# Copying the accumulators of the second FFN product out of PSUM by ScalarE instead of VectorE, for second halves and the last row

### What is the reference?

```python
x = x + layernorm(attention(layernorm(x), w_qkv, w_proj))
# then, with hs = layernorm(x):
scores = einsum('bsd,d->bs', hs, w_router)
top_scores, top_idx = top_k(scores, k)                  # k = S / 2
selected = take_along_axis(hs, top_idx[:, :, None], axis=1)
h = gelu(einsum('bkd,df->bkf', selected, W1) + b1)
processed = einsum('bkf,fd->bkd', h, W2) + b2
update = sigmoid(top_scores)[:, :, None] * processed
x = x + layernorm(hs.at[top_idx].add(update))
```

### What does the change do?

F2 tiles of every second half (h = 1), and all F2 tiles of the last row, get the kind F2A: ScalarE copies them out with `activation(Identity)`, which adds the bias. The 24 other tiles stay with VectorE. 40 of 64 copies move. The order of the list and TensorE's work are as before; the counters that the others wait for follow the new owner.

```diff
-BY_ACT = ("Q", "P", "F1")
+BY_ACT = ("Q", "P", "F1", "F2A")
+
+
+def kind_of(it):
+
+    return "F2A" if it[0] == "F2" and (it[2] == 1 or it[1] == R - 1) else it[0]
...
         UIX[_whole] = len(UKIND)
-        UKIND.append(_it[0])
-        ACNT.append((ACNT[-1] if ACNT else 0) + (_it[0] in BY_ACT))
-        VCNT.append((VCNT[-1] if VCNT else 0) + (_it[0] not in BY_ACT))
+        UKIND.append(kind_of(_it))
+        ACNT.append((ACNT[-1] if ACNT else 0) + (kind_of(_it) in BY_ACT))
+        VCNT.append((VCNT[-1] if VCNT else 0) + (kind_of(_it) not in BY_ACT))
...
                 elif kind == "F2":
                     r, h, dt, k = it[1:]
-                    if k < 3:
+                    if k < 3 or kind_of(it) == "F2A":
                         continue
                     it = it[:4]
                     computed(e, it)
-                    if h == 1 and dt == 0:
-                        computed(e, ("U", r, 0, 3))
+                    if dt == 0 and r > 0:
+                        computed(e, ("U", r - 1, 1, 3))
                     e.tensor_scalar(out=utT[:, dt * 512:(dt + 1) * 512], in0=OV[BANK[it]],
                                     scalar1=b2c[:, dt:dt + 1], scalar2=None,
                                     op0=ALU.add).then_inc(sem["v_ov"], 1)
...
+                elif kind == "F2":
+                    r, h, dt, k = it[1:]
+                    if k < 3 or kind_of(it) != "F2A":
+                        continue
+                    it = it[:4]
+                    computed(e, it)
+                    if dt == 0:
+                        computed(e, ("U", r, 0, 3) if h else ("U", r - 1, 1, 3))
+                    e.activation(out=utT[:, dt * 512:(dt + 1) * 512], in_=OV[BANK[it]],
+                                 func=AF.Identity, bias=b2c[:, dt:dt + 1]).then_inc(sem["a_ov"], 1)
```

### Where does the old version spend its time?

One profiled execution on the slowest core, in us unless ns is written; L12 is line 12 of the kernel. 1 busy time (PEld: TensorE's weight loads), 2 busy tenths in 40 slices (PEclk: granted clock), 3 DMA queues, 4 the chain that ended last, 5 costly groups with the idle time before them and its releaser, 6 DMA issues.

```text
span 3182.0 us, 65825 instructions; the slowest of 8 cores (3124.5 to 3182.0 us)
## 1 busy us (share of the span) xinstructions
PE 2719.2 (85%) x22118; PEld 1377.9 (43%) x22118; DVE 1224.3 (38%) x2432; ACT 1643.8 (52%) x1928; POOL 884.1 (28%) x1437
## 2 busy tenths in 40 slices
PE   4878888877798899988798899988799888887995
PEld 2444444444344444444344455434344444433442
DVE  4445553455414333455333433354333322341222
ACT  3245678734447677433446777533356777521130
POOL 1224433332512211331422322231332211232211
PEclk9999999998899999999999999999999999998998
DMA  7678987644454555665575555665465645465663
GB/s 232 180 227 254 296 283 239 216 141 134 147 182 151 187 176 183 206 210 168 164 240 179 186 192 183 197 200 177 143 217 180 195 130 167 124 205 170 213 189 116
DMA packets 269520, 603.09 MB, mean 190 GB/s; under 512 B 31336, under 2 KB 89744, under 8 KB 269200
## 3 DMA queue, kind: packets, MB, share of 16 engines
q1 hardware_dynamic: 188368, 326.98, 35.4%
q0 software_dynamic: 80832, 271.90, 24.3%
HBM read 425.74 MB, written 173.02 MB: 188 GB/s over the span
## 4 chain that ended last, share of the span: by engine, by line
PE 59%; issue 11%; DMA 10%; DVE 7%; ACT 7%; POOL 3%; another core or an unknown queue 1%; DVEq 0%; ACTq 0%; POOLq 0%; SPq 0%
PE OV L810 10%; PE OV L752 10%; PE PS L658 7%; PE OV L769 6%; PE OV L737 6%; PE PV L685 5%; ACT attb L1205 5%; PE OV L798 4%; PE PV L798 4%; DVE st L832 3%; DMA y<-x2f,idr 3%; PE PV L810 2%; PE PS L668 2%; DMA xin<-x 2%; DMA x2f<-x_d,idr 2%
## 5 line engine op out<-in xcount | busy, mean ns | idle before, releaser
L1205 ACT ACTIVATE attb<-PS,cpool 128x1024 bf16<-128x1024 f32 (+3 forms) x1280 | 1187.3, 984 | 698.6 <-PE PS L668 375.6
L658 PE MATMUL PS<-qt,stage 64*128 64x512 bf16 (+3 forms) x2560 | 383.0, 357 | 138.1 <-ACT attb L1205 133.7
L685 PEld LDWEIGHTS PV<-stage,attb 128*128 128x128 bf16 x8704 | 351.8, 99 | 176.7 <-issue 71.9
L685 PE MATMUL PV<-stage,attb 128*128 128x65 bf16 x8704 | 380.7, 195 | 35.3 <-DVE aot L894 21.5
L810 PE MATMUL OV<-zg,stage 128*128 128x512 bf16 x1664 | 395.7, 387 | 9.9 <-ACT zg L1251 3.9
L752 PE MATMUL OV<-h1T,stage 128*128 128x512 bf16 x1136 | 281.1, 395 | 25.0 <-DVE g_ut L1016 13.4
L1269 POOL TENSOR_SCALAR lcol<-st 128x1 f32<-128x1 f32 x160 | 46.8, 292 | 866.1 <-DVE st L835 862.5
L737 PE MATMUL OV<-wv,h1T 128*128 128x512 bf16 x1024 | 249.0, 390 | 21.4 <-DVE vst L915 13.2
L769 PE MATMUL OV<-wpj,ao 128*128 128x512 bf16 x944 | 233.5, 394 | 32.7 <-ACT pf L1224 15.9
L752 PE MATMUL OV<-h1T,zg 128*128 128x512 bf16 x896 | 222.6, 398 | 32.5 <-DVE kqs L923 16.7
L810 PEld LDWEIGHTS OV<-zg,stage 128*128 128x128 bf16 x1664 | 155.8, 99 | 213.5 <-issue 55.2
(11 more groups left out here) (190 smaller groups left out, 3027.6 us busy)
## 6 DMA issues: line engine op xcount, KB each, us to landing
stage<-w_t SPq DMA_DIRECT2D x512, 256.0 KB
stage<-wqk_t SPq DMA_DIRECT2D x144, 256.0 KB
xin<-x POOLq DMA_DIRECT2D x60, 512.0 KB
xr<-x POOLq DMA_DIRECT2D x60, 512.0 KB
x_d<-xr POOLq DMA_DIRECT2D x60, 512.0 KB
y<-pf POOLq DMA_DIRECT2D x60, 512.0 KB
v_d<-vst POOLq DMA_DIRECT2D x32, 528.0 KB
stage<-v_d SPq DMA_DIRECT2D x32, 528.0 KB
```

Source lines behind the costliest of these rows:

```text
L658: mm = e.matmul(out=PS[s % 2][:, hh * 512 + n0:(hh + 1) * 512], lhsT=kt_[g % 2][hh * 64:hh * 64 + 64, kt * 128:(kt + 1) * 128], rhs=qt[g % ...
L685: mm = e.matmul(out=PVq[:, hh, q, 0:HD + 1], lhsT=attb[s % 4][:, hh * 512 + q * 128:hh * 512 + (q + 1) * 128], rhs=vt_[g % 2][:, (kt * 2 + ...
L1205: e.activation(out=attb[s % 4].rearrange("p (h q) -> p h q", h=2)[:, :, n0:512], in_=PS[s % 2].rearrange("p (h q) -> p h q", h=2)[:, :, n0 ...
```

### How fast was the old version?

| | value |
|---|---|
| time, median of 3 runs | 3180.95 us |
| profiled execution, own time | 3183.87 us |
| its span, slowest core | 3182.0 us |
| busy PE (TensorE matmul) | 2719.2 us, 85% |
| busy DVE (VectorE) | 1224.3 us, 38% |
| busy ACT (ScalarE) | 1643.8 us, 52% |
| busy POOL (GpSimd) | 884.1 us, 28% |
| chain that ended last | PE 59%, issue 11%, DMA 10%, DVE 7%, ACT 7% |

### What was predicted before the run?

The prediction took TensorE to bound the kernel where the change acts. From 3181 us it took off 12 us of bank waits and added 4 us for delayed exponentials: 3173 us, range 3156 to 3189 us.

### What happened to the run time?

The edit saved 1.1% of the run time.

In the first measurement three executions of the changed kernel took 3142 to 3148 us where the kernel before took 3180 to 3184 us: a ratio of 0.9888, 95% interval 0.9865 to 0.9910. Measured again beside the kernel before, in the last runs of this study, the ratio is 0.9908 (0.9872 to 0.9945). The change makes the kernel about 1% faster, 30 to 36 us, where 8 us were forecast.

What follows compares the result with a forecast made beforehand.

Steps and rivals of the forecast that it cites:

- The place and the direction: Stretches multiplying second halves: TensorE's waits for banks VectorE empties late, about 20 us in all, would shrink.
- the 24 copies behind the last attention step: Closing part of the kernel: moving these copies to ScalarE changes nothing, as both engines are mostly idle there.
- The waits won back: Stretches multiplying second halves: 12 of about 20 us of TensorE's waits for late-emptied banks would go.
- The 4 us given back: Attention stretches: 16 moved copies of 0.69 us hold up exponentials on ScalarE, a third felt, costing 4 us.
- The feared case: ScalarE's fixed order: copies wait behind projection copies held by their store, 16 at 1.5 us each, giving 3205 us.

### Why was the prediction too small: the half clock behind each wait was left out?

**Main cause.** TensorE waited in two places of the run for a PSUM bank that VectorE emptied late, because layer-norm and ranking work stood ahead of the copy in its fixed order. In the longest case VectorE began the copy 3.3 us after the product's end; ScalarE, whose exponentials were done by then, begins it after 0.1 us, and TensorE's wait falls from 4.4 to 1.1 us. With only the 16 copies among the attention steps moved, cores 0 to 3 were faster by 17.6 us (3138.1 to 3120.5 us), and the two attention blocks (query block 1 of rows 2 and 3) where five of the longest waits lay shrank from 162.8 and 154.5 us to 153.4 and 145.4 us. With the copies moved, but VectorE made to wait for the product and to work 0.75 us for each as before, the blocks took 154.7 and 145.3 us: what counts in them is when the bank comes free, and not VectorE's load.

**The place and the direction were right.** The prediction said that the gain would come from TensorE's waits for banks in the stretches where second halves are multiplied, and that the 24 copies behind the last attention step would change nothing. With only these 24 moved the ratio was 0.9972 (0.9934 to 1.0011) and cores 0 to 3 took 3139.6 us against 3138.1 us. For the mean of the cores this holds; for the slowest core see below.

**The waits won back were near the estimate.** 12 of 20 us were to go. On cores 0 to 3, over the whole run, TensorE's waits for this copy came to 22.9 us a core before and to 13.4 us after (12.0 for ScalarE, 1.4 for the VectorE copies that stayed): 9.5 us. In the two blocks alone all of TensorE's waits fell from 41.5 to 30.5 us, by 11.0 us.

**The step that failed: a wait was priced at its idle time.** The forecast took 12 us of idle time off, added 4 us for delayed exponentials, and put what TensorE's clock does around a wait at nothing. In the traces the granted clock is 0.50 around the long waits. Behind the wait of 4.4 us eight matmuls took 3.57 us instead of 1.89 us, at a granted clock of 0.50, the lower of the two levels (1.2 GHz). This wait cost 4.4 + 1.7 = 6.1 us; after the change 1.1 us is left of it. Added up over the records of the granted clock as length times missing share, the two blocks lost 12.4 us a core to the lower clock before and 4.7 us after. This term of 7.7 us was missing: 11.0 + 7.7 = 18.7 us against the 17.3 us by which the two blocks shrank (a record at half clock can reach into the idle time before it, so a little is counted twice). The Trainium skill, TensorE: Matmul & The Clock Gate, Part 1, says that the array's activity monitor grants either half or full clock, by how busy the array has been lately. Here every record below full speed says 0.5, and all eight waits of 3.4 us and more for this copy in the two blocks on cores 0 to 3 have such a record at them. With both terms put right the sum would be 3181 - 11 - 8 = 3162 us, still above the 3142 to 3148 us measured first and the 3153 us measured again; the rest is under what stays open.

**The 4 us given back did not show.** The moved copies were to delay exponentials. TensorE waited 133.0 us for exponentials before, 135.9 us with the change and 131.9 us with only the 16 copies among the attention steps moved, so there is no clear loss. A copy takes 687 ns on ScalarE. The Trainium skill, ScalarE: Activation LUTs, What ACT_TABLE_LOAD costs, gives about 280 ns + 0.833 ns per element for an activation with a bias column, an estimate of 707 ns for 512 elements. The trace is within 3% of it. No table load came in with Identity: 12 loads on ScalarE before and after.

**The feared case did not come.** Copies stuck behind a projection copy that waits for its store were to cost 1.5 us each. On core 1 the longest wait of TensorE for one of the moved copies is 1.6 us, and all together are 11.6 us.

**What stays open.** The two blocks, and the mean of cores 0 to 3 with the 16 copies among the attention steps moved, explain 17 to 20 us. In the second measurement of the whole change the mean of all eight cores fell by 24 us (3150.7 to 3127.0 us) and the slowest core by 30 us (3182.7 to 3152.6 us, ratio 0.9908, 0.9872 to 0.9945). With only the 16 copies moved the ratio was 0.9924 both times, about 24 us. The cores of one execution lie 29 to 80 us apart, so the slowest of eight says little about the others. Its distance from the mean of the eight tells more: it was 23.2 us with only the 24 closing copies moved and 23.9 us with the whole change, against 30.3 and 30.2 us in the kernel before on the two chips and 28.1 and 29.8 us with only the 16 copies moved, each within 3 to 6 us. Over all that were compared it was 24.4 us where the closing copies were moved (19 executions) and 29.7 us where they were not (56), a difference of 5.3 us (within 3.5). So the closing copies may be worth about 5 us to the slowest core, though nothing to the mean; this was looked for only after the runs, and how it would come about is not shown.

### What carries over to other kernels?

When an engine with a fixed order empties PSUM for TensorE, ask what stands ahead of the copy in its list when the product ends, not how busy it is on average or how long the copy takes: moving the copy to the engine with the shorter list took the wait from 4.4 to 1.1 us, while the copy itself gained 0.06 us. Price a TensorE wait of several microseconds at its idle time and the matmuls at half clock behind it; here that was two thirds more again (7.7 us on 11.0 us). Where a second engine's load might be the cause, leave its load in place and move only the release.

### What was not expected of the hardware?

Short waits were cheap and long ones were not, but length alone does not decide. In the changed kernel, in query block 1 of row 3 on core 1, waits of 0.6 to 1.1 us for the copy left the granted clock at 1.00. In the two blocks of the kernel before, on cores 0 to 3, all eight waits of 3.4 to 4.5 us for this copy had a record of 0.5 at them, but only five of the eight of 2.8 us and two of the four of 2.5 us. A wait of 1.8 to 2.0 us for another VectorE result (`aot`) in the second block was followed by one on all four cores before, and on three of four with the change.

On each chip one die took longer than the other for some stretches, in runs where the clocks of the dies were nearly alike. In the first profile of the kernel before (mean granted clock 0.956 to 0.962 on cores 0 to 3, 0.952 to 0.961 on cores 4 to 7), the block qc 1 of row 3 took 153.6 to 155.4 us on cores 0 to 3 and 158.0 to 169.2 us on cores 4 to 7, and the stretch of the closing F2 with the last ranking 74.4 to 74.9 us against 79.5 to 91.0 us; on the second chip cores 0 to 3 were the slow ones. With only the 16 copies among the attention steps moved the block shrank by 9.1 us on cores 0 to 3 and by 8.0 us on cores 4 to 7.

The traces show where the slower die loses part of this. Core 6 of the kernel before, in that block:

```profile
PE OV L769 <- ACT pf L1224: 9.4, 1, 9.4
...
2281.65 2.12 ACT L1205 ACTIVATE attb<-PS,cpool 128x1024 bf16<-128x1024 f32 x2 [8.97 <-remote]
2283.66 0.59 ACT L1224 COPY pf<-OV 128x512 f32<-128x512 f32 x1
```

TensorE waits 9.4 us for a projection copy of ScalarE (7.5 and 11.5 us on cores 5 and 7, 1.0 us on cores 0 to 3), and ScalarE itself was idle for 8.97 us before the exponential ahead of that copy; `remote` means that the profile names nothing on this core that ended it. Idle times of over 2.5 us of this kind on ScalarE add up to 7.5 to 45.9 us on each of cores 4 to 7 and to 0 to 2.6 us on each of cores 0 to 3. What ends them, and why on one die, was not tried.
